# Message weights read from a bank of PSUM, and gathers without a bound, in a graph attention layer

### Which function is being tuned?

```python
x_n = layernorm(x); h = (x_n @ W).reshape(n, H, C)
alpha = leaky_relu(a_src[src] + a_dst[dst])          # per edge and head
alpha = exp(alpha - segment_max(alpha, dst)[dst])
msg = alpha / segment_sum(alpha, dst)[dst] * h[src]
x = x + relu(layernorm(segment_sum(msg, dst) + bias) * gamma + beta)
x = x + ffn(layernorm(x))                            # router, top 2 of 8 experts, gelu, layernorm
```

### What was edited?

ACT writes the exponential twice: first into PSUM (`psV`, in bank 6), then into SBUF (`we`) as before. DVE's messages read their weights from `psV`; ACT's own messages still read `we`. The sums `psA` go from two banks in turn to one, and `psC` moves to bank 5. The gathers are issued without a bound on their indices.

```diff
--- before.py
+++ after.py
@@ -317,7 +317,7 @@
             NODE_V accshift NOHAS merged0 MTILE merged1 MNODE merged2 AD MAXSELF merged3 ZN mergedshift SHIFT self_d
             HI REST MID LO num0 num1 num2 num3 EDGE_V den ZE rden LE biased0 biased1 D biased2 DMIN biased3
             st msg0 mv msg1 gam msg2 normed msg3 xmid """ + " ".join(MSGS[4:]) + " st_m mv_m", 3)
-        act2 = Ticks(sem("act2"), "asrc oh ln2 y2 lhs rexp carried acc wself oh_b* we carry msgs0 ln1 y1 msgs", 3)
+        act2 = Ticks(sem("act2"), "asrc oh ln2 y2 lhs rexp carried acc wself oh_b* we we_act carry msgs0 ln1 y1 msgs", 3)
         pe2 = Ticks(sem("pe2"), "agg0 lT agg1 lastT agg nodemax router turned* expand carry", 3)
         sp2 = Ticks(sem("sp2"), "stored", 3)
         fin = At(0, 1, 0)
@@ -343,8 +343,9 @@
         psT, psR, psM = bank[0][0:SR, 0:P], bank[0][:, P:P + SR], bank[0][:, P + SR:P + 4 * SR]
         psO = [bank[i][:, :].bitcast(BF16)[:, 0:TILES // 2 * P] for i in (1, 2)]
         psE = bank[3][:, 0:3 * 2 * H * TILES]
-        psA = [bank[i][:, 0:HC1] for i in (4, 5)]
-        psC, psZ = bank[6][0:1, 0:AW], bank[7][0:1, 0:D + 1]
+        psA = bank[4][:, 0:HC1]
+        psC, psZ = bank[5][0:1, 0:AW], bank[7][0:1, 0:D + 1]
+        psV = bank[6][:, 0:TILES * H].rearrange("p (t h) -> p t h", h=H)
         psF = [bank[i][:, :] for i in (0, 1)]
         psU = [bank[i][:, :] for i in (2, 3, 4, 5)]
         psY = [bank[i][:, :].rearrange("p (q d) -> p q d", d=D) for i in (6, 7)]
@@ -578,7 +579,6 @@
                 pool.sem_inc(s_idx[j], 16)
             for j in range(PAIR_RING):
                 pool.wait_ge(s_tab[j], 16 * (len(range(j, PAIRS, PAIR_RING)) + 1))
-            bound = pool.to_reg(BLOCKS * P - 1)
 
             def gather(at, follows):
                 slot = at.slot()
@@ -594,7 +594,7 @@
                         hold(pool, s_granted)
                     pool.indirect_dma_start(rows[:, slot, t, :], None, table,
                                             bass.IndirectOffsetOnAxis(ap=idx[slot][:, t:t + 1], axis=0),
-                                            bounds_check=bound, oob_is_err=False).then_inc(s_rows[slot], 16)
+                                            bounds_check=None, oob_is_err=False).then_inc(s_rows[slot], 16)
 
             walk(pool, total, gather)
 
@@ -694,7 +694,7 @@
                             act2.wait(pe, "msgs", at, -1)
                         elif t % 2 == 0 and t // 2 < len(MSGS):
                             dve2.wait(pe, MSGS[t // 2], at, -1)
-                        mm = pe.matmul(psA[q], oh[:, q, t, :], msg[:, q, t, :], start=(t == 0), stop=(t == TILES - 1))
+                        mm = pe.matmul(psA, oh[:, q, t, :], msg[:, q, t, :], start=(t == 0), stop=(t == TILES - 1))
                     pe2.mark(name, mm)
 
                 sums(range(0, CUTS[0]), "agg0")
@@ -805,7 +805,7 @@
             pe.wait_ge(s_walked_act, 1)
             pe.wait_ge(s_walked_dve, 1)
             for t in range(TILES):
-                mm = pe.matmul(psA[0], oh[:, 0, t, :], msg[:, 0, t, :], start=(t == 0), stop=(t == TILES - 1))
+                mm = pe.matmul(psA, oh[:, 0, t, :], msg[:, 0, t, :], start=(t == 0), stop=(t == TILES - 1))
             fin_pe.mark("agg", mm)
             fin_act.wait(pe, "lhs'", fin)
             pe.matmul(psZ, m_lhs[:, 1:2], x_o[:, 1, 0:D + 1], start=False, stop=False, skip_group_check=True)
@@ -937,16 +937,17 @@
                 pe2.wait(act, "agg", at)
                 dve2.wait(act, "num3", at, -1)
                 pe2.wait(act, "carry", at, -1)
-                of_last("acc", lambda: act.activation(acc[:, 0:HC1], psA[q], ACT.Copy))
+                of_last("acc", lambda: act.activation(acc[:, 0:HC1], psA, ACT.Copy))
                 dve2.wait(act, "self_d", at)
                 of_last("wself", lambda: act.activation(ws[:, :], zs[:, :], ACT.Exp))
                 one_hots_b(at, 1)
                 dve2.wait(act, "DMIN", at)
-                act2.mark("we", act.activation(we[:, s, :, :], le[:, :, :], ACT.Exp))
+                act2.mark("we", act.activation(psV, le[:, :, :], ACT.Exp))
+                act2.mark("we_act", act.activation(we[:, s, :, :], le[:, :, :], ACT.Exp))
                 pe2.wait(act, "carry", at)
                 of_last("carry", lambda: act.activation(carry[:, :], psC, ACT.Copy))
 
-                act2.wait(act, "we", at)
+                act2.wait(act, "we_act", at)
                 def messages(tiles, name):
                     for t in tiles:
                         for h in range(H):
@@ -979,7 +980,7 @@
                                      ACT.Copy, scale=r_f[:, h:h + 1])
             fin_act.mark("carried", ins)
             fin_pe.wait(act, "agg", fin)
-            fin_act.mark("acc", act.activation(acc[:, 0:HC1], psA[0], ACT.Copy))
+            fin_act.mark("acc", act.activation(acc[:, 0:HC1], psA, ACT.Copy))
             fin_dve.wait(act, "self_d", fin)
             fin_act.mark("wself", act.activation(ws[:, :], zs[:, :], ACT.Exp))
             fin_dve.wait(act, "mv", fin)
@@ -1203,7 +1204,7 @@
                     mark(name, dve.tensor_tensor(
                         msg[:, s, t:t + 2, :].rearrange("p t (h c) -> p t h c", h=H),
                         rows[:, s, t:t + 2, 0:HC1].rearrange("p t (h c) -> p t h c", h=H),
-                        over(we[:, s, t:t + 2, :], C + 1), ALU.mult))
+                        over(psV[:, t:t + 2, :], C + 1), ALU.mult))
 
 
                 r_sc, r_mn = r_m[:, 0, :], r_m[:, 1, :]
@@ -1309,7 +1310,7 @@
                 biased(0)
                 biased(1)
                 own("LE")
-                act2.wait(dve, "we", at, -1)
+                act2.wait(dve, "we_act", at, -1)
                 mark("D", dve.tensor_tensor(le[:, :, :], ze[:, :, :], edge_v[:, :, H:], ALU.subtract))
                 biased(2)
                 own("D")
```

### What did one profiled run look like?

How to read it: one execution, slowest core, us unless ns; L and a number is a source line. 1 busy time by engine, 2 the same in 40 slices (tenths; PEclk the granted TensorE clock), 3 DMA queues, 4 the chain that set the end, 5 groups by cost and what they waited for, 6 DMA issues and landing times. The chain is left out here.

```text
span 4157.5 us, 64196 instructions
## 1 busy us (share of the span) xinstructions
PE 2414.1 (58%) x12498; PEld 1684.2 (41%) x12498; DVE 2288.2 (55%) x9740; ACT 1501.8 (36%) x4685; POOL 1773.2 (43%) x1684
## 2 busy tenths in 40 slices
PE   8544445444544454444554454455444448999999
PEld 6333333333333333333333333333333335666666
DVE  6355555555555555554555555555555564655656
ACT  5343334433443334433444433344433332222211
POOL 0355555455555555555555555555555520000000
PEclk9766666666666666666666666666666668999999
DMA  7533443344434444434434344434444331111111
GB/s 203 170 112 119 123 127 112 116 120 118 121 118 121 124 120 120 120 115 121 132 111 127 118 121 125 127 111 126 121 119 125 116 101 50 36 35 41 35 36 38
DMA packets 236150, 452.04 MB, mean 109 GB/s; under 512 B 57463, under 2 KB 166797, under 8 KB 236109
## 3 DMA queue, kind: packets, MB, share of 16 engines
q0 software_dynamic: 80032, 229.58, 20.7%
q1 hardware_dynamic: 154870, 220.98, 15.9%
q10 hardware_dynamic: 1207, 1.09, 0.1%
HBM read 408.49 MB, written 43.00 MB: 109 GB/s over the span
## 5 line engine op out<-in xcount | busy, mean ns | idle before, releaser
L595 POOL DMA_INDIRECT rows<-table,idx x1666 | 1767.6, 1061 | 1495.5 <-DVE msg L1203 1020.2
L697 PE MATMUL bank<-msg,oh 128*128 128x260 f32 x3304 | 1054.0, 479 | 281.3 <-DVE msg L1203 277.7
L697 PEld LDWEIGHTS bank<-msg,oh 128*128 128x128 f32 x3304 | 776.9, 245 | 543.4 <-DVE msg L1203 389.6
L730 PE MATMUL bank<-adsh_p,ohT 128*128 128x24 bf16 x1666 | 65.0, 182 | 957.6 <-DVE adsh_p L1288 941.7
L1252 DVE TENSOR_REDUCE node_v<-bank 128x70 f32<-128x210 f32 x119 | 44.8, 376 | 1025.9 <-remote 1004.0
L953 ACT ACTIVATE msg<-rows,we 128x65 f32<-128x65 f32 x1904 | 478.4, 333 | 0.3 <-ACTq L97 0.2
L730 PEld LDWEIGHTS bank<-adsh_p,ohT 128*128 128x128 bf16 x1666 | 53.6, 105 | 1019.3 <-DVE adsh_p L1288 1003.0
L1203 DVE TENSOR_TENSOR msg<-rows,we 128x520 f32<-128x520 f32 x595 | 407.9, 686 | 1.2 <-DVEq L97 0.7
L940 ACT ACTIVATE acc<-bank 128x260 f32<-128x260 f32 x118 | 45.7, 387 | 1004.1 <-PE bank L674 672.6
L778 PE MATMUL bank<-w_sb,msg 128*128 128x256 f32 x1536 | 339.4, 379 | 0.0
L765 PE MATMUL bank<-rows,w_sb 128*128 128x512 f32 x768 | 336.0, 595 | 4.3 <-DMA w_sb<-in_L_ffn_W 4.3
(11 more groups left out here) (232 smaller groups left out, 3537.3 us busy)
## 6 DMA issues: line engine op xcount, KB each, us to landing
dst_b<-in_dst SPq DMA_DIRECT2D x121, 896.0 KB
rows<-table,idx POOLq DMA_INDIRECT x1666
tab_w<-table SPq DMA_DIRECT2D x120, 134.5 KB
x_w<-in_x_rows SPq DMA_DIRECT2D x120, 128.0 KB
x_mid<-x_o SPq DMA_DIRECT2D x119, 128.0 KB, 1.7
table<-fx SPq DMA_DIRECT2D x50, 269.0 KB, 3.0
fx<-x_mid SPq DMA_DIRECT2D x26, 512.0 KB, 3.7
w_sb<-in_x_rows SPq DMA_DIRECT2D x51, 256.0 KB, 3.1
```

The source lines that it names most:

```text
L595: pool.indirect_dma_start(rows[:, slot, t, :], None, table, bass.IndirectOffsetOnAxis(ap=idx[slot][:, t:t + 1], axis=0), bounds_check=boun ...
L697: mm = pe.matmul(psA[q], oh[:, q, t, :], msg[:, q, t, :], start=(t == 0), stop=(t == TILES - 1))
L730: mm = pe.matmul(psE[:, t * 6 * H:(t + 1) * 6 * H], ohT[:, s, t, :], adsh_p[:, :, :].rearrange("p a r -> p (a r)"), start=True, stop=True)
```

### What were the times without the change?

| | before |
|---|---|
| median time, us (3 runs) | 4139.7 (4138.94 to 4146.62) |
| profiled execution: its own time, us | 4159.22 |
| profiled execution: span, us | 4157.5 |
| mean granted PE clock | 0.721 of full speed |
| PE busy | 2414.1 us (58%) |
| DVE busy | 2288.2 us (55%) |
| ACT busy | 1501.8 us (36%) |
| POOL busy | 1773.2 us (43%) |

### Faster or slower?

New time over old: 1.0336, so slower.

| | before | after |
|---|---|---|
| median time, us | 4139.3 (8 runs, 4124.2 to 4154.8) | 4277.7 (8 runs, 4275.8 to 4279.4) |
| ratio | | 1.0336, 95% interval 1.0317 to 1.0354 |
| span of the profiled execution, us | 4157.5 | 4273.5 |
| mean granted PE clock | 0.721 | 0.711 |
| DVE busy, us | 2288.2 | 2290.1 |

The change made the kernel 3.4% slower on this chip. DVE works as long as before (2 us more), so nearly all of the 116 us between the spans is idle time of DVE. These lines of the page after answer to the earlier trace rows; PE's sums (L697) and ScalarE's copy of them (acc) are added.

The account below looks back on a forecast made before the run. The edge walk's chain of messages, PE's sums and small products, node_v, edge_v and exponential was taken to bound the kernel, not POOL. Small terms were absorbed by slack, nothing of size on the path: 4139 us, range 4108 to 4163.

Parts of the forecast that it names:

- The step that failed: Edge walk, gathers: POOL idle 1495.5 us beside 1767.6 busy isn't the limit; shorter or less disturbed gathers only add idle time.
- A second step: Edge walk: DVE's idle 8.6 us before node_v and 2.9 before last_p per step, behind PE, takes up the root's slip.
- the messages cost nothing: DVE's messages with one PSUM operand: under 10 ns of difference each, under 6 us over 595 of them.
- message 0 isn't delayed by a second exponential: Start of the messages: DVE needs only the first exponential, ending at 2005.05 while DVE is in statistics until 2005.42.
- the second slips ScalarE's root by little: ACT's second exponential delays its messages and root by up to 0.25 us; DVE's L1334 slips by as much.
- the single bank of sums brings no wait: PE's sums: no new wait, since each step's sums already wait for the copy of the step before.
- The strongest way to a slower time: Slack isn't real, second exponential counts in full: 119 x 0.25 = 30 us, 4170 us; chance of slower 0.26.
- One sentence: Quieter gathers and messages shift PE's start and granted clock: some tens of microseconds back; chance of over 0.2% faster 0.30.

### Why was the prediction wrong?

The main cause: the kernel's walk is governed by the train of 14 gathers that GpSimd issues in each step, and the change made that train denser; while the gathers follow each other closely, DVE and ACT see what PE has finished late. The changed kernel was forecast at 4139 us (4108 to 4163); it took 4277.7 beside 4139.3, 3.4% slower. With the gathers of the changed kernel spaced by a short memset it took 3980.4 us beside 4311.1 for the changed kernel on the same chip. With half of the gathers left out of the kernel before it took 3193.9 beside 4239.1. With the bytes per row cut from 1076 to 256 the time of the changed kernel did not move (1.0174 times the kernel before, against 1.0169).

The traces show where the time lies. In each step DVE reads PE's results three times: it casts last_p, then reduces node_v, then edge_v, and the exponential and the messages follow. Means of 117 of the 119 steps, in us, from one edge_v to the next:

| | before | changed | changed, second chip | gathers spaced, second chip |
|---|---|---|---|---|
| edge_v to the first gather | 3.9 | 3.9 | 3.9 | 4.1 |
| train of 14 gathers | 19.0 | 17.9 | 17.8 | 20.6 |
| end of the train to the next edge_v | 4.4 | 6.6 | 6.9 | 1.1 |
| whole step | 27.3 | 28.3 | 28.6 | 25.9 |
| steps with node_v before the train's end | 33 | 0 | 0 | 114 |

The train waits for the messages and so starts a fixed time after edge_v, and in both kernels the next edge_v comes only after the train. GpSimd is idle between the trains and the step is still as long as train and tail. In the kernel before, node_v got through ahead of the train's end in 33 of the 117 steps, and these took 25.4 us; the other 84 took 28.1. In the changed kernel no step gets through. The train is 1.1 us shorter and the tail behind it 2.1 us longer, 1.0 us a step; over 117 steps that is the 116 us between the spans.

- The step that failed: "POOL is idle 1495.5 us beside 1767.6 busy, so it isn't the limit", with shorter or quieter gathers ending only in more idle time. The gathers did get shorter (1061 to 979 ns) and GpSimd idler (1748.2 us). But while gathers follow closely, the other engines' results are seen late: last_p starts 9.8 us in the mean after PE was recorded at the product that it reads, where it was 3.0 us before. GpSimd had idle time and still set the pace.
- A second step failed with it: the idle 2.9 us ahead of last_p and 8.6 us ahead of node_v were read as PE's queue, so as a part of the chain that the change does not touch. The page names PE for 181.9 of the 341.4 us ahead of last_p, but for node_v it says "remote", and no engine, for 1004.0 of 1025.9. With half of the gathers and every PE instruction kept, node_v waited 31.7 us in all in place of 1025.9. It was the gathers' wait.
- Right: the messages cost nothing (681 ns against 686; 10 ns were allowed). Right: message 0 isn't delayed by a second exponential (it starts 2.4 us behind edge_v in both kernels), and the second slips ScalarE's root by little: DVE's wait for it grew from 9.1 to 27.0 us in all, 0.15 us a step where up to 0.25 was allowed for. PE reaches the product for last_p 10.4 us behind edge_v before and 10.6 after, so nearly all of the loss arises behind it. Right: the single bank of sums brings no wait (PE's idle time ahead of the sums was 281.3 us and is 273.3).
- The strongest way to a slower time that was given, 4170 us, priced a second exponential of 0.25 us a step in full. The loss was more than four times as large and came from elsewhere.
- One sentence let quieter gathers and messages shift when PE starts, and allowed for some tens of microseconds back. The sign was wrong: the time rose by 138 us. Nor is the clock the cause: over the walk its mean was 0.65 before (not near half, as the prediction had it), 0.64 in the changed kernel and 0.65 with the gathers spaced, and PE is idle in the long waits.

How the two parts bring it about: the kernel with only the weights in PSUM (with the second exponential and the moved banks) cost 0.86% with a mean gather of 1021 ns, the missing bound alone 0.59% with 1009 ns; the full change cost 1.7% on another chip where the kernel before takes about the same time. With either part alone, too, no step had node_v ahead of the train's end, and the mean step took 28.4 and 28.2 us. The Trainium skill, SBUF — State Buffer, section "SBUF: two separate sides", states that a DVE operation with two SBUF inputs contends with a GpSimd operation that reads SBUF. The trace agrees: in the steps shown, the first gather beside the messages took 1.74 us when these read both operands from SBUF and 1.08 when one came from PSUM.

That both parts cost because they pack the gathers closer is inferred: they shorten them, closer gathers go with longer waits, and spacing them gives the time back. No run put the spacing of before back under the change by itself. With only the weights in PSUM most gathers still start 1.30 us apart, as before, and only the first of a train are shorter; so it may also count where the train stands against PE's results, which no run separates from its density. Nor was the pause tried without the memset.

The Trainium skill, Perfetto Trace Analysis, section "Tensor Engine Instruction (MATMUL, LD_WEIGHTS)", says that the profile's end of a matmul is estimated. No run here shows how far the recorded ends are off: in one step of the changed kernel the sums are recorded as ended at 2015.46 us and their copy starts at 2026.85. Whether PE finished its sums late or only its signal came late can't be told from these runs, nor through what the gathers hold it up. Why the kernel before takes 4139 us on one chip and 4239 to 4246 on others is open too. An estimate: had its 33 quick steps taken as long as the others, 28.06 in place of 25.44, it would have been 33 x 2.62 = 86 us slower, 4225 us. That would be most of the difference, but no trace of it on the slower chips was kept.

### What carries over to other kernels?

An engine that is idle half of the time can still set the pace, if what it does holds up the others while it does it. When several engines wait together and all go on as a train of gathers ends, suspect the gathers and test with fewer, or with a pause between them, before making them faster. Idle time behind a matmul is no proof that PE was working.

### What did the runs show of the hardware?

- While trains of indirect gathers run, about 1 us each with 0.3 us between, results pass between the other engines up to 11 us late in the step shown of 28 us; with gathers 1.47 us from start to start (and a memset between them) much less than with 1.25. The bytes that they move make no difference (54.71 or 229.58 MB).
- SyncE is delayed too: two transfers issued one behind the other came 2.8 us apart in the changed kernel, 1.5 in the kernel before and 0.8 with the gathers spaced (medians of the 120 pairs).
- Taking the bound from a gather took its 1.00 us to 0.95 (the most common durations in the timelines), and, with nothing else changed, made the kernel 0.59% slower.
- Adding 604 us of memsets to GpSimd made the kernel 331 us faster than the changed kernel on the same chip.
